# Graph layer with linear attention: key and query features worked on in their PSUM bank, placement matrices by columns, row scales ahead of the low parts

**Profile.** The page is one execution under the profiler, slowest core; times in us unless marked ns, Lnnn a source line. Parts: engine busy times, 40 slices in busy tenths (PEclk is TensorE's granted clock), DMA queues, the critical chain, the costliest instruction groups (busy, mean ns, idle before and its releaser), DMA issues. The chain is left out here.

```text
span 1654.2 us, 27434 instructions
## 1 busy us (share of the span) xinstructions
PE 1476.3 (89%) x8552; PEld 653.7 (40%) x8552; DVE 1149.1 (69%) x2243; ACT 706.6 (43%) x1143; POOL 896.3 (54%) x883
## 2 busy tenths in 40 slices
PE   4988889999999999989999999989986999889995
PEld 2544433333333333434444344434433444553331
DVE  7988645665655655578788888868877666356777
ACT  4787533332333333223333333333434667424443
POOL 1002177777777777767777777777772445100000
PEclk9999989999999999989999999999997999999997
DMA  7899688888888888767777777777777335436674
GB/s 226 287 328 332 229 255 260 257 260 254 255 254 256 263 258 285 241 178 220 228 224 228 226 231 225 223 245 226 218 205 210 154 152 200 150 109 214 225 238 149
DMA packets 163487, 379.44 MB, mean 229 GB/s; under 512 B 26437, under 2 KB 32215, under 8 KB 163363
## 3 DMA queue, kind: packets, MB, share of 16 engines
q0 software_dynamic: 62720, 205.57, 41.2%
q1 hardware_dynamic: 99923, 171.27, 30.3%
q10 hardware_dynamic: 720, 1.06, 0.2%
HBM read 300.77 MB, written 78.23 MB: 229 GB/s over the span
## 5 line engine op out<-in xcount | busy, mean ns | idle before, releaser
L1083 POOL DMA_INDIRECT rows<-y_rows,idxT x516 | 519.9, 1008 | 178.3 <-issue 167.5
L1417 DVE SCALAR_TENSOR_TENSOR acc<-bank,maskt,acc 128x512 f32 x392 | 275.9, 746 | 181.5 <-PE bank L1972 137.0
L848 ACT ACTIVATE mb<-bank,ones,ncols 128x512 f32<-128x512 f32 x98 | 76.4, 779 | 372.4 <-PE bank L1861 372.4
L1972 PE MATMUL bank<-part,plc 128*128 128x512 f32 x392 | 213.0, 626 | 0.7 <-ACT part L842 0.7
L842 ACT COPY part<-bank 128x512 f32<-128x512 f32 x196 | 113.2, 577 | 169.0 <-PE bank L1962 168.3
L1861 PE MATMUL bank<-Wg,xtb 128*128 128x512 f16 x588 | 137.2, 384 | 16.3 <-DVE xtb L1354 7.2
L1962 PE MATMUL bank<-rows,hots 128*32 128x512 f16 x1548 | 114.3, 401 | 34.2 <-DMA rows<-y_rows,idxT 28.7
L1861 PE MATMUL bank<-Wk,xta 128*128 128x512 f16 x588 | 139.4, 388 | 0.0
L1861 PE MATMUL bank<-Wq,xta 128*128 128x512 f16 x588 | 137.3, 384 | 0.0
L1861 PE MATMUL bank<-KVP,qT 128*128 128x512 f16 x588 | 136.9, 383 | 0.0
L1861 PE MATMUL bank<-ztg,G 128*128 128x512 f16 (+1 forms) x624 | 134.9, 368 | 0.0
(11 more groups left out here) (314 smaller groups left out, 2421.1 us busy)
## 6 DMA issues: line engine op xcount, KB each, us to landing
xta<-xt_rows SPq DMA_DIRECT2D x98, 256.0 KB, 4.0
x_rows<-xhl SPq DMA_DIRECT2D x49, 256.0 KB, 3.6
xt_rows<-xtb SPq DMA_DIRECT2D x49, 256.0 KB, 3.7
y_rows<-yb SPq DMA_DIRECT2D x49, 256.0 KB, 3.3
xr<-x_rows SPq DMA_DIRECT2D x49, 256.0 KB, 4.2
z_rows<-zn SPq DMA_DIRECT2D x49, 256.0 KB, 2.0
zt_rows<-ztg SPq DMA_DIRECT2D x49, 256.0 KB, 2.0
zq<-z_rows SPq DMA_DIRECT2D x49, 256.0 KB, 2.7
```

Source lines behind the costliest of these rows:

```text
L848: nc.scalar.activation(mb[:, :], of[:, :], ACT.Relu, scale=ncols[:, col:col + 1], bias=ones[:, 0:1]).then_inc(f_min, 1)
L1083: pool.indirect_dma_start(out=row_slot(s, k).rearrange("p a d -> p (a d)"), out_offset=None, in_=y_rows, in_offset=bass.IndirectOffsetOnAx ...
L1417: nc.vector.scalar_tensor_tensor(out=flat(acc, tile + m), in0=placed_bank(s)[:, :], scalar=maskt[:, m, s:s + 1], in1=flat(acc, tile + m), ...
L1972: nc.tensor.matmul(placed_bank(s)[:, :], plc[:, s // WG % 3, s % WG, :], part32[:, s % 2, :], start=True, stop=True).then_inc(placed, 1)
```

**Old kernel.**

| | before |
|---|---|
| median of 3 runs | 1651.33 us (1648.65 to 1652.07) |
| profiled execution | 1655.98 us, span 1654.2 us |
| TensorE busy | 1476.3 us (89%) |
| VectorE busy | 1149.1 us (69%) |
| ScalarE busy | 706.6 us (43%) |
| GpSimd busy | 896.3 us (54%) |
| mean granted TensorE clock | 0.968 |

**Task.**

```python
xn = _layernorm(x)
x = x + segment_sum(edge_weight[:, None] * xn[src], dst, n) @ Wg + bg + mix(xn) 
x = x + ffn(_layernorm(x))

def mix(x):                       # _feature_map(t) = elu(t) + 1
    q = _feature_map(x @ Wq + bq).reshape(b, s, H, D)
    k = _feature_map(x @ Wk + bk).reshape(b, s, H, D)
    v = (x @ Wv + bv).reshape(b, s, H, D)
    kv = jnp.einsum('bshd,bshe->bhde', k, v)
    z = 1.0 / jnp.einsum('bshd,bhd->bsh', q, k.sum(axis=1))
    out = jnp.einsum('bshd,bhde,bsh->bshe', q, kv, z)
    return out.reshape(b, s, H * D) @ Wp + bp
```

**Patch.** The buffers `kf`, `qk` and `qs` go; every step on key and query features reads and writes the PSUM bank. The next product into that bank now waits for the last step that reads it (for keys the low part and the sum, for queries the low part) instead of the first. The key's low part and sum move from the second slot after the product into the first, right behind the first step, and ScalarE's high part follows them there. Placement matrices are made one at a time, as 128 columns of an iota compared with a per-partition scalar, which needs no `iota128`. In the head and the tail loop the row scales are made at the start of the fourth tick instead of behind its low part.

```diff
             def k_higher(t):
-                nc.scalar.activation(kh[:, t % 2, :], kf[:, t % 2, :], ACT.Copy, scale=scf[:, 5:6]).then_inc(k_high, 1)
+                nc.scalar.activation(kh[:, t % 2, :], bank[5][:, :], ACT.Copy, scale=scf[:, 5:6]).then_inc(k_high, 1)
             def q_higher(t):
-                nc.scalar.activation(qhl[:, 0, :], qs[:, :], ACT.Copy, scale=QS).then_inc(q_high, 1)
+                nc.scalar.activation(qhl[:, 0, :], q_bank(t)[:, :], ACT.Copy, scale=QS).then_inc(q_high, 1)
...
-            pool.iota(iota128[:, :, :], pattern=[[1, P], [0, WG]], base=0, channel_multiplier=0,
-                      allow_small_or_imprecise_dtypes=True).then_inc(pool_set, 1)
...
             def head_tick(g, j):
+                group_work(head, g, j, scales, 3)
                 group_work(head, g, j, first_half, 0)
...
-                group_work(head, g, j, scales, 3)
...
-                nc.vector.tensor_tensor(plc[:, w % 3].rearrange("p g m -> p m g"), iota128[:, :, :],
-                                        tgt[:, WG * w:WG * w + WG].rearrange("p (a g) -> p a g", a=1).broadcast_to([P, P, WG]),
-                                        ALU.is_equal).then_inc(placing, 1)
+                for m in range(WG):
+                    s = WG * w + m
+                    ins = nc.vector.tensor_scalar(plc[:, w % 3, m, :], iota16[:, :], tgt[:, s:s + 1], None, ALU.is_equal)
+                ins.then_inc(placing, 1)
...
             def k_whole(t):
-                at_least(dve, k_high, t - 1)
-                at_least(dve, k_low, t - 1)
-                at_least(dve, k_summed, t - 1)
-                nc.vector.scalar_tensor_tensor(out=kf[:, b, :], in0=bank[5][:, :], scalar=cols[:, 1:2], in1=mb[:, :],
+                nc.vector.scalar_tensor_tensor(out=bank[5][:, :], in0=bank[5][:, :], scalar=cols[:, 1:2], in1=mb[:, :],
             def k_lower(t):
-                nc.vector.scalar_tensor_tensor(out=kl[:, b, :], in0=kf[:, b, :], scalar=scf[:, 5:6],
+                nc.vector.scalar_tensor_tensor(out=kl[:, b, :], in0=bank[5][:, :], scalar=scf[:, 5:6],
             def k_sum(t):
-                nc.vector.tensor_tensor(ksacc[0:n, :], ksacc[0:n, :], kf[0:n, b, :], ALU.add).then_inc(k_summed, 1)
+                nc.vector.tensor_tensor(ksacc[0:n, :], bank[5][0:n, :], ksacc[0:n, :], ALU.add).then_inc(k_summed, 1)
...
             def q_times_sum(t):
-                nc.vector.tensor_tensor(qk[:, :], kf[:, 0, :], ksb[:, :], ALU.mult).then_inc(q_summed, 1)
+                nc.vector.tensor_tensor(q_bank(t)[:, :], q_bank(t)[:, :], ksb[:, :], ALU.mult).then_inc(q_summed, 1)
             def q_share(t):
-                nc.vector.tensor_tensor(by_head(qs[:, :]), by_head(qk[:, :]),
+                nc.vector.tensor_tensor(by_head(q_bank(t)[:, :]), by_head(q_bank(t)[:, :]),
...
-                for slot_of, after, work in ((k_slot, 2, k_sum), (k_slot, 2, k_lower), (q_slot, 2, q_lower)):
+                for slot_of, after, work in ((q_slot, 2, q_lower),):
...
-                for slot_of, after, work in ((k_slot, 1, k_whole), (q_slot, 1, q_shares)):
+                for slot_of, after, work in ((k_slot, 1, k_whole), (k_slot, 1, k_lower), (k_slot, 1, k_sum), (q_slot, 1, q_shares)):
...
             def tail_tick(g, j):
+                group_work(tail, g, j, scales, 3)
                 if exists(g, j):
                     low_parts(tail, g, j, zn, zh[:, j % 2, :], zl[:, j % 2, :], 2)
...
-                group_work(tail, g, j, scales, 3)
...
             def k_product(t):
-                at_least(pe, f_used, t)
+                at_least(pe, k_low, t)
+                at_least(pe, k_summed, t)
...
             def q_product(t):
-                pe.wait_ge(f_used, n - 1)
+                if t < 2:
+                    pe.wait_ge(k_summed, T)
+                at_least(pe, q_low, t - 1)
```

More of the change, by code:

```diff
@@ L230, in build @@
         wlT = put("wlT", [P, NSG], F16)
-        tgt = put("tgt", [P, NGR], F16)
+        tgt = put("tgt", [P, NGR], F32)
         maskt = put("maskt", [P, 2, NGR], F32)
@@ L234, in build @@
         tileof = put("tileof", [1, NGR], I32)
-        iota128 = put("iota128", [P, P, WG], F16)
         iota32 = put("iota32", [P, W, WS], F16)
@@ L248, in build @@
         KVP16 = over(rV, ("KVP16", [P, 2, C, D], F16))
-        qk, qs, qhl, kvt = over(
-            rA, ("qk", [P, D], F32), ("qs", [P, D], F32), ("qhl", [P, 2, D], F16), ("kvt", [P, C, P], F32))
+        qhl, kvt = over(rA + 8 * D, ("qhl", [P, 2, D], F16), ("kvt", [P, C, P], F32))
         qT = over(rP, ("qT", [P, 2, 2, C, P], F16))
@@ L268, in build @@
             rG, ("xhl", [P, 4, 2, D], F16), ("xtb", [P, 2, 2, C, P], F16), ("yb", [P, 2, 2, D], F16))
-        kf, ksacc, mb, xta, hots, plc, part32 = over(
-            rW, ("kf", [P, 2, D], F32), ("ksacc", [P, D], F32), ("mb", [P, D], F32), ("xta", [P, 2, 2, C, P], F16),
+        ksacc, mb, xta, hots, plc, part32 = over(
+            rW + 8 * D, ("ksacc", [P, D], F32), ("mb", [P, D], F32), ("xta", [P, 2, 2, C, P], F16),
             ("hots", [P, 3, 2, W, WS], F16), ("plc", [P, 3, WG, P], F32), ("part32", [P, 2, D], F32))
@@ L888, in _ @@
             act.wait_ge(y_low, T)
-            act.wait_ge(pool_set, 21)
+            act.wait_ge(pool_set, 20)
             for s in range(K_FIRST, SLOTS_END):
-                for slot_of, after, work in ((k_slot, 1, k_feature), (q_slot, 1, q_feature), (k_slot, 2, k_higher),
-                                             (q_slot, 2, q_higher)):
+                for slot_of, after, work in ((k_slot, 1, k_feature), (q_slot, 1, q_feature), (q_slot, 2, q_higher)):
                     t = tile_of(slot_of, s - after)
@@ L902, in _ @@
                 keep_part(s)
+                t = tile_of(k_slot, s - 1)
+                if t is not None:
+                    k_higher(t)
                 t = tile_of(q_slot, s - 3)
@@ L1021, in _ @@
                       allow_small_or_imprecise_dtypes=True).then_inc(pool_set, 1)
-            pool.iota(iota128[:, :, :], pattern=[[1, P], [0, WG]], base=0, channel_multiplier=0,
-                      allow_small_or_imprecise_dtypes=True).then_inc(pool_set, 1)
-            pool.wait_ge(pool_set, 16)
+            pool.wait_ge(pool_set, 15)
             for m in (ident, ident16):
@@ L1027, in _ @@
                                    pattern=[[-1, P]], channel_multiplier=1).then_inc(pool_set, 1)
-            pool.wait_ge(pool_set, 18)
+            pool.wait_ge(pool_set, 17)
             for b in range(2):
                 pool.memset(headmask[b * HD:(b + 1) * HD, b * HD:(b + 1) * HD], 1.0).then_inc(pool_set, 1)
-            pool.wait_ge(pool_set, 20)
+            pool.wait_ge(pool_set, 19)
             pool.nop(nofuse=True).then_inc(consts_made, 1)
@@ L1431, in k_whole @@
             def k_whole(t):
-                b = t % 2
                 dve.wait_ge(f_exp, t + 1)
-                at_least(dve, k_high, t - 1)
-                at_least(dve, k_low, t - 1)
-                at_least(dve, k_summed, t - 1)
-                nc.vector.scalar_tensor_tensor(out=kf[:, b, :], in0=bank[5][:, :], scalar=cols[:, 1:2], in1=mb[:, :],
+                nc.vector.scalar_tensor_tensor(out=bank[5][:, :], in0=bank[5][:, :], scalar=cols[:, 1:2], in1=mb[:, :],
                                                op0=ALU.mult, op1=ALU.max).then_inc(f_used, 1)
@@ L1443, in k_lower @@
                 at_least(dve, m_done, t - 1)
-                nc.vector.scalar_tensor_tensor(out=kl[:, b, :], in0=kf[:, b, :], scalar=scf[:, 5:6],
+                nc.vector.scalar_tensor_tensor(out=kl[:, b, :], in0=bank[5][:, :], scalar=scf[:, 5:6],
                                                in1=kh[:, b, :], op0=ALU.mult, op1=ALU.subtract).then_inc(k_low, 1)
             def k_sum(t):
-                b, n = t % 2, LAST if t == T - 1 else P
-                dve.wait_ge(f_used, t + 1)
+                n = LAST if t == T - 1 else P
                 at_least(dve, k_summed, t)
-                nc.vector.tensor_tensor(ksacc[0:n, :], ksacc[0:n, :], kf[0:n, b, :], ALU.add).then_inc(k_summed, 1)
+                nc.vector.tensor_tensor(ksacc[0:n, :], bank[5][0:n, :], ksacc[0:n, :], ALU.add).then_inc(k_summed, 1)
             by_head = lambda ap: ap.rearrange("p (h d) -> p h d", h=H)
@@ L1456, in q_whole @@
                 dve.wait_ge(f_exp, T + t + 1)
-                at_least(dve, q_summed, 3 * t)
-                nc.vector.scalar_tensor_tensor(out=kf[:, 0, :], in0=q_bank(t)[:, :], scalar=cols[:, 2:3], in1=mb[:, :],
+                nc.vector.scalar_tensor_tensor(out=q_bank(t)[:, :], in0=q_bank(t)[:, :], scalar=cols[:, 2:3], in1=mb[:, :],
                                                op0=ALU.mult, op1=ALU.max).then_inc(f_used, 1)
@@ L1462, in q_times_sum @@
                 dve.wait_ge(f_used, T + t + 1)
-                at_least(dve, q_scaled, t)
-                nc.vector.tensor_tensor(qk[:, :], kf[:, 0, :], ksb[:, :], ALU.mult).then_inc(q_summed, 1)
```

(10 more changed lines are left out.)

**Forecast.** The prediction took TensorE to set the time in the long middle and expected the gain in the row loops. It summed 1651.3 - 5 - 2 - 1 to 1643.5 us, between 1635 and 1653.

**After the run.** Change in run time: -2.6%.

The changed kernel takes 1605.68 us (median of 10 runs, 1598.09 to 1610.32) against 1649.55 us (10 runs of before): ratio 0.9737, 95% interval 0.9709 to 0.9765, so 39 to 48 us less, 43 in the middle of the interval. The profiled execution has a span of 1598.9 us; before it was 1654.2 us. The trace of before puts the last key sum at 676.5 us and the last low part of a query at 1229.5 us, earlier than the 770 and 1320 us given for the ends of these parts; the stretches of 400 to 600 and 800 to 1000 us lie inside them all the same.

A forecast was written before the change was run, and what follows sets the result against it.

The forecast's parts named there:

- In the long middle TensorE sets the time: Key and query stretches: TensorE busy 189.5 and 186.9 of 200 us, VectorE with 79 and 37 us to spare.
- Working in PSUM instead of SBUF should change a step by a few hundredths, so it moves little: VectorE's feature steps in the middle: a few hundredths of a microsecond either way per step, not on the path.
- The term for the middle: Key and query stretches together: 0 to 2 us counted for the changes to VectorE's steps there.
- Placement matrices, 0.4 to 0.5 us a pair instead of 0.61, off the path: VectorE in the middle: making them by columns saves about 15 us of its work in all, not on the path.
- Row scales first, 5 us in the gate stretch: Gate stretch: bias columns made first are ready when ScalarE comes; of some 5.9 us waiting, 5 us reach TensorE.
- 2 us in the head loop: Head loop: the same ScalarE wait for the bias column, in fewer places, counted as 2 us gained.
- The strongest way to the other side: Adjacent key slots, 8 pairs: next key product waits for low part, sum and high part; 1661 us; slower 0.11.

**Why the prediction was wrong.**

The forecast was 1643.5 us, between 1635 and 1653 (its terms, 1651.3 - 5 - 2 - 1, give 1643.3); the changed kernel took 1605.68 us. The main cause of the measured outcome, 43 us less: steps on the key and query features had two operands in SBUF, and each time GpSimd started a gather while such a step ran, the gather ended 0.82 us after the step instead of 0.95 us after its own start. GpSimd issues 784 gathers one after another, nearly without a wait, 0.95 us and a pause of 0.30 us each, and this chain set the length of the middle of the kernel. With one operand in the PSUM bank the gathers are not held back: their busy time fell from 788.9 to 744.3 us, and the chain from first to last start from 1035.4 to 986.9 us. With the operands alone put back in SBUF the kernel took 1638.58 us, 33 us more than the changed one's 1605.68. With 189 of the 784 gathers left out of the kernel before, it took 1586.48 us against 1651.41.

- **"In the long middle TensorE sets the time": this step failed.** It rested on TensorE's 189.5 busy us of 200 and left out GpSimd, busy 153.55 us in the same row. In the page GpSimd's pauses are put down to "issue", not to another engine; 153 of them at 0.30 us, read in the timeline, fill the 200 us (199.5). TensorE's missing 5% was mostly its wait for rows: 42.2 us in all are put down to gathers in the waits of before (28.7, 4.3, 4.2, 2.8 and 2.2 us), 17.7 us after. With one gather in four left out TensorE is busy 199.2 and 200.0 us of 200.
- **"Working in PSUM instead of SBUF should change a step by a few hundredths, so it moves little": the premise was right, the conclusion not.** The low part takes 751 ns instead of 748, the key sum 681 instead of 682. The price of two SBUF operands is paid by another engine. With 174 extra VectorE steps of 0.56 us the kernel took 1601.85 us when they had one PSUM operand and 1616.89 us when both were in SBUF. The term for the middle was 0 to 2 us; with the operands alone put back the kernel lost 33 us.
- **Placement matrices, 0.4 to 0.5 us a pair instead of 0.61, off the path: right as far as can be measured.** A pair went from 0.61 to about 0.50 us (48.8 us for 98 pairs, since its two steps overlap); with the pairs put back the kernel took 1602.41 us, not measurably different, though the gathers were busy 3.8 us longer.
- **Row scales first, 5 us in the gate stretch: right.** ScalarE's wait for the bias column fell from 8.5 to 1.4 us and the stretch from 164.3 to 157.7 us; with the scales put back it took 164.5 us and the kernel 1611.33 us.
- **2 us in the head loop: not there.** ScalarE's wait for the bias column fell from 4.7 to 1.0 us, but the loop took 171.6 us before and 171.9 after. With the scales put back to the end of the tick the wait was 6.0 us and the loop took 172.9 us, so their place was worth 1 us there at most in these traces.
- **The strongest way to the other side, stalls of the next key product of up to 2.1 us each, 17 us in all: mostly covered, as argued.** One came: the second key product waited 5.9 us for the key sum, where the second product of before waited 3.8 us for the first feature step. The other five waits for the sum are 0.8 us together. TensorE's waits before and after (total us, times, longest):

```profile
PE bank L1861 <- DVE kf L1437: 3.8, 1, 3.8
```

```profile
PE bank L1860 <- DVE ksacc L1448: 6.7, 6, 5.9
```


Sum: 33 us from the operands and 3 to 6 us from the scales (3.3 us by the ratios, 5.7 us by the medians) are 36 to 39 of 43 us. The rest is not settled. The paired comparisons cost 3.8 us of gather time in the trace, which the times can't resolve. GpSimd's long pause where keys turn into queries was 9.2 us before and 5.3 us after, but it took 4.4 to 10.8 us in the changed variants without a pattern.

Before the change, a rule of the Trainium skill could have pointed to this. Its page "SBUF — State Buffer", section "SBUF: two separate sides", says that VectorE and GpSimd share a pair of SBUF ports, and that a VectorE operation with two SBUF inputs holds it against a GpSimd operation that reads SBUF. The traces agree: gathers take up to 1.48 us instead of 0.95 during such steps and keep 0.95 during steps with a PSUM operand. The page also says that the one that starts first holds the pair for its whole instruction and the other fully blocks. That a VectorE step that runs first holds the gather is what the traces show, though the gather ended 0.82 us after the step and not 0.95. That a gather that runs first holds the step they don't show: in the kernel before, 28 low parts of keys that started during a gather took 748 ns on average, and so did the 21 others. Here the measurement decides.

**What to carry to other kernels.**

Count an engine that issues DMAs by its period, not by its busy share: start to start times the number of issues, and where that fills the stretch, it can be the bottleneck even at 76% busy. When GpSimd is that engine, look at which VectorE steps read two SBUF operands; with one operand in PSUM these steps took at most 0.01 us longer here, and the gathers were free. Leaving out a quarter of the suspected chain's links is a quick test of whether it sets the time, and two dummy steps that differ only in one operand's memory price a conflict that no busy time shows.

**What the runs showed of the hardware that I had not expected.**

- A gather of 128 rows, issued by GpSimd, took 0.95 us, and a VectorE step with two SBUF operands held it only when the step had started before it, by about 0.03 us or more (of those 0.03 to 0.06 us ahead, a few held none); a gather not already held took no notice of steps that started later. Held gathers ended 0.82 us after the step's end (0.81 to 0.83 us nearly throughout, for float32 steps of 0.56 to 0.75 us and for float16 steps of 0.29 us alike). The comparison for two groups, which reads float16 and writes float32, held them too, but they ended 0.66 to 0.70 us after its end. Comparisons of one SBUF tensor with a scalar column held them as well, to 1.04 us at most.
- Steps with one PSUM and one SBUF operand were not seen to hold a gather: 76 gathers that started during such extra steps took 0.946 us on average, 80 during the same steps with both operands in SBUF took 1.135 us.
- How much such steps cost in all doesn't follow from their length: about 59 us of comparisons cost 3.8 us of gather time, the feature steps' 172 us cost 36.5 us (780.8 against 744.3). Why the comparisons cost so little was not tested.
